# Projections moved into the normalisation's block, ternary weights made in an earlier stage, output stored by chunks

### What does this kernel compute?

```python
x = x + mamba(_layernorm(x), ...)
x = x + cross_attention(_layernorm(x), ctx, ctx, W_q, W_k, W_v, W_o)
x = x + decoder_block(_layernorm(x), ...)          # causal attention, then a mixture of experts
x = x + linear_attention(_layernorm(x), w_qkv, w_proj, b_proj)
x = x + one_weight_cross_attention(_layernorm(x), ctx, mask, W, b)
x = x + feed_forward(_layernorm(x), W1, b1, W2, b2)

def _layernorm(x, eps=1e-05):
    m = jnp.mean(x, axis=-1, keepdims=True)
    v = jnp.var(x, axis=-1, keepdims=True)
    return (x - m) / jnp.sqrt(v + eps)

def _ternary(w):
    scale = jnp.maximum(jnp.mean(jnp.abs(w)), 1e-08)
    w_t = jnp.clip(jnp.round(w / scale), -1.0, 1.0)
    return w + jax.lax.stop_gradient(w_t - w)

def feed_forward(x, W1, b1, W2, b2):               # W1 is 1024 x 256, W2 256 x 1024
    h = jax.nn.gelu(x @ _ternary(W1).T + b1, approximate=False)
    return h @ _ternary(W2).T + b2
```

### What was edited?

`norm` takes a list of tiles. TensorE runs through them behind its last variance, in the same block: a tile waits until its chunk is scaled, until its bank is free of the normalisation's means and variances, and, where it says so, until another tile has been taken. VectorE and ScalarE take the tiles behind their own part of the normalisation, and VectorE can run other steps between two of its tiles. Cross attention, linear attention, the second cross attention and the feed-forward hand their projections in this way, ordered by chunk. The ternary weights are loaded and made in linear attention, between its evictions, and stay until the feed-forward, whose two layers are one list. Each chunk of the output is stored once its last tile has been added.

```diff
+            if tiles:
+                pe.wait_ge(moved.sem, moved.at(16 * len(loads)))
+            for n, t in enumerate(tiles):
+                if n < NCH:
+                    if centre:
+                        pe.wait_ge(centred.sem, centred.at(n + 1))
+                elif n < 2 * NCH:
+                    pe.wait_ge(newton.sem, newton.at(n - NCH + 1))
+                else:
+                    old = n - 2 * NCH
+                    pe.wait_ge(taken[tiles[old].engine].sem, taken[tiles[old].engine].at(count[old]))
+                if t.chunk is not None:
+                    if affine:
+                        pe.wait_ge(normed.sem, normed.at((t.chunk + 1) * C))
+                    elif t.chunk < BY_POOL:
+                        pe.wait_ge(scaled.sem, scaled.at(t.chunk + 1))
+                    else:
+                        pe.wait_ge(scaled_dve.sem, scaled_dve.at(t.chunk - BY_POOL + 1))
+                if t.after:
+                    pe.wait_ge(went_by.sem, went_by.at(t.after))
+                if t.needs is not None:
+                    pe.wait_ge(taken[tiles[t.needs].engine].sem, taken[tiles[t.needs].engine].at(count[t.needs]))
+                multiply(pe, ps, t, n % 8).then_inc(summed.sem, 1)
...
+def take_tiles(eng, name, k, tiles, beside=()):
...
+    for n, t in enumerate(tiles):
+        if t.engine != name:
+            continue
+        eng.wait_ge(summed.sem, summed.at(n + 1))
...
+        t.take(eng, k.ps[0:t.rows, n % 8, 0:t.cols]).then_inc(taken.sem, 1)
+        own += 1
+        while went < len(beside) and beside[went][0] <= n:
+            if went:
+                eng.wait_ge(went_by.sem, went_by.at(went))
+            if beside[went][1]:
+                eng.wait_ge(taken.sem, taken.at(own))
+            beside[went][2](eng).then_inc(went_by.sem, 1)
+            went += 1
...
 (linear attention)
+        ones = k.sb("lones", [P, P], ctx=ctx)
+        steps(k, "chain", [("dve", lambda e: e.memset(ones[:], 1.0))])
...
+        SCALE = 13
+        tiles.insert(SCALE, Tile([(k.inv[:], s[:])], "dve", lambda e, bank: e.tensor_scalar(
+            r[:], bank, D / (D * FF), 1e-8, ALU.mult, ALU.max), cols=2, after=2))
+        beside = [(1, False, lambda e: e.tensor_reduce(s[:, 0:1], w1[:], AX.X, ALU.add, apply_absolute_value=True)),
+                  (3, False, lambda e: e.tensor_reduce(s[:, 1:2], w2[:], AX.X, ALU.add, apply_absolute_value=True)),
+                  (SCALE, True, lambda e: e.reciprocal(r[:], r[:]))]
+        later = ternary_steps(w1[:], r[:, 0:1], space[:]) + ternary_steps(w2[:], r[:, 1:2], space[:])
+        beside += [(SCALE + 2 * n, False, step) for n, step in enumerate(later)]
+        norm(k, X, XN, loads=[(w[:], a["lin_qkv"]), (wo[:], a["lin_proj"]), (bias[:], a["lin_bias"]),
+                              (same[:], a["same_head"]), (w1[:], a["ff_w1"]), (w2[:], a["ff_w2"])],
+             tiles=tiles, beside=beside)
...
 (feed-forward)
+        done = [first_layer(0)]
+        for h in range(NCH):
+            if h + 1 < NCH:
+                done.append(first_layer(h + 1))
+            second_layer(h, done[h])
+        norm(k, X, XN, loads=[(b1[:], a["ff_b1"]), (b2[:], a["ff_b2"])], tiles=tiles, out=out)
...
 (the block's SyncE part in norm)
+                if out is not None:
+                    for c in range(NCH):
+                        last = max(n for n, t in enumerate(tiles) if t.completes == c)
+                        sp.wait_ge(taken["dve"].sem, taken["dve"].at(count[last]))
+                        sp.dma_start(chunk(out, c), chunk(src, c)).then_inc(out_stored.sem, 16)
+                    sp.wait_ge(out_stored.sem, out_stored.at(16 * NCH))
```

More of the change, by code:

```diff
@@ L88, in load, with norm @@
     moved.passed(16 * len(pairs))
-def norm(k, src, dst, centre=True, eps=EPS, weight=None, bias=None, loads=(), later=(), later_in=None, fills=()):
+def norm(k, src, dst, centre=True, eps=EPS, weight=None, bias=None, loads=(), later=(), later_in=None, fills=(),
+         tiles=(), beside=(), out=None):
     nc, ps = k.nc, k.ps
@@ L100, in norm @@
     scaled, scaled_dve, normed, filled = k.sig("scaled"), k.sig("scaled_dve"), k.sig("normed"), k.sig("filled")
+    summed, taken, done, count = k.sig("summed"), signals_taken(k), *takes_of(tiles)
+    went_by, out_stored = k.sig("went_by"), k.sig("out_stored")
     affine = weight is not None
@@ L177, in _ @@
                         scale(c - 2)
+            take_tiles(dve, "dve", k, tiles, beside)
         @block.scalar
@@ L213, in _ @@
                     affine_chunk(c)
+            take_tiles(act, "act", k, tiles)
         @block.gpsimd
@@ L243, in norm, with __init__, signals_taken, takes_of @@
     filled.passed(len(fills))
+    summed.passed(len(tiles))
+    went_by.passed(len(beside))
+    out_stored.passed(16 * NCH if out is not None else 0)
+    for name in taken:
+        taken[name].passed(done[name])
 class Tile:
-    def __init__(self, products, engine, take, rows=P, cols=W, then=None):
+    def __init__(self, products, engine, take, rows=P, cols=W, then=None, chunk=None, after=0, needs=None,
+                 completes=None):
         self.products, self.engine, self.take, self.rows, self.cols = products, engine, take, rows, cols
-        self.then = then
+        self.then, self.chunk, self.after, self.needs, self.completes = then, chunk, after, needs, completes
+def signals_taken(k):
+    return {"act": k.sig("taken_act"), "dve": k.sig("taken_dve")}
+def takes_of(tiles):
+    done = {"act": 0, "dve": 0}
+    count = []
+    for t in tiles:
+        done[t.engine] += 1
+        count.append(done[t.engine])
+    return done, count
+def multiply(pe, ps, t, bank):
+    for i, (lhs, rhs) in enumerate(t.products):
+        mm = pe.matmul(ps[0:t.rows, bank, 0:t.cols], lhs, rhs, start=(i == 0), stop=(i == len(t.products) - 1))
+    return mm
+def take_tiles(eng, name, k, tiles, beside=()):
+    summed, taken, went_by = k.sig("summed"), k.sig("taken_" + name), k.sig("went_by")
+    own, went = 0, 0
+    for n, t in enumerate(tiles):
+        if t.engine != name:
+            continue
+        eng.wait_ge(summed.sem, summed.at(n + 1))
+        if t.after:
+            eng.wait_ge(went_by.sem, went_by.at(t.after))
+        t.take(eng, k.ps[0:t.rows, n % 8, 0:t.cols]).then_inc(taken.sem, 1)
[7 more added lines that the diff above has]
+            went += 1
 class Pending:
@@ L315, in _ @@
                 step(dve).then_inc(went_by.sem, 1)
+            if beside:
+                dve.wait_ge(went_by.sem, went_by.at(len(beside)))
             take_all(dve, "dve")
@@ L1267, in cross @@
         cx = k.sb("cx", [P, C, B * S2], ctx=ctx)
-        norm(k, X, XN, loads=[(cx[:], a["ctx"])] + [(t[:], a["cross_" + n]) for t, n in zip(w, "qkvo")])
         recip = k.sb("recip", [P, B * CPB * C, W], ctx=ctx)
@@ L1276, in cross @@
         for b, job in enumerate(jobs):
-            for m in range(C):
[L1278 to L1282, removed]
+            for h in range(CPB):
+                for m in range(C):
+                    prods = [(w[0][:, c, m * P:(m + 1) * P], XN[:, c, b * T + h * W:b * T + (h + 1) * W])
+                             for c in range(C)]
+                    tiles.append(Tile(prods, "act", copy_to(job.q[:, m, h * W:(h + 1) * W]), chunk=b * CPB + h))
+        for b, job in enumerate(jobs):
+            for m in range(C):
+                prods = [(w[1][:, c, m * P:(m + 1) * P], cx[:, c, b * S2:(b + 1) * S2]) for c in range(C)]
                 tiles.append(Tile(prods, "dve", dve_copy_to(job.kk[:, m, :]), cols=S2))
@@ L1285, in cross @@
             tiles.append(Tile(prods, "dve", dve_copy_to(job.v[0:S2, 0, :]), rows=S2, cols=D))
-        project(k, tiles)
+        norm(k, X, XN, loads=[(cx[:], a["ctx"])] + [(t[:], a["cross_" + n]) for t, n in zip(w, "qkvo")], tiles=tiles)
         pending = attention(k, jobs, S2, False, recip, 9, w[3], ctx)
@@ L1733, in run_tiles, with linear @@
         s.passed(2 * NT)
-def linear(k, a):
+def linear(k, a, w1, w2):
     nc, ps, X = k.nc, k.ps, k.X
@@ L1746, in linear @@
         same = k.sb("same_head", [P, P], ctx=ctx)
-        norm(k, X, XN, loads=[(w[:], a["lin_qkv"]), (wo[:], a["lin_proj"]), (bias[:], a["lin_bias"]),
-                              (same[:], a["same_head"])])
         q = k.sb("lq", [P, C, N], ctx=ctx)
@@ L1761, in linear @@
-        for h in range(NCH):
+        for h in range(NCH):
+            for t in range(h * W // P, (h + 1) * W // P):
+                x = [XN[:, c, t * P:(t + 1) * P] for c in range(C)]
+                tiles.append(Tile([(x[c], w[:, c, D:2 * D]) for c in range(C)], "act",
+                                  copy_to(kt[:, t, 0:D], ACT.Relu), cols=D, chunk=h))
+                tiles.append(Tile([(x[c], w[:, c, 2 * D:3 * D]) for c in range(C)], "dve",
+                                  dve_copy_to(vt[:, t, :]), cols=D, chunk=h))
@@ L1762, in linear @@
             for m in range(C):
```

(53 more changed lines are left out.)

### Where does the old version spend its time?

How to read it: one execution, slowest core, us unless ns; L and a number is a source line. 1 busy time by engine, 2 the same in 40 slices (tenths; PEclk the granted TensorE clock), 3 DMA queues, 4 the chain that set the end, 5 groups by cost and what they waited for, 6 DMA issues and landing times. The chain is left out here.

```text
span 2990.6 us, 38704 instructions
## 1 busy us (share of the span) xinstructions
PE 2374.3 (79%) x12420; PEld 1200.4 (40%) x12421; DVE 1957.9 (65%) x1762; ACT 1794.5 (60%) x2789; POOL 1311.3 (44%) x492
## 2 busy tenths in 40 slices
PE   5688888888868888888877667797787499868778
PEld 2344444444334444444435123223222355545333
DVE  4699999999669999999964657515913122233440
ACT  4799999999479999999951440270064211122330
POOL 2089998999508999999951110000000300020000
PEclk8899999999989999999996889898889699979889
DMA  2320001000133000100000400010012400010000
GB/s 77 90 76 28 25 29 39 28 25 28 41 88 77 28 25 29 39 28 28 25 20 3 113 36 1 9 40 11 1 34 88 174 21 21 20 43 9 28 0 28
DMA packets 59817, 116.17 MB, mean 39 GB/s; under 512 B 13619, under 2 KB 21811, under 8 KB 58304
## 3 DMA queue, kind: packets, MB, share of 16 engines
q1 hardware_dynamic: 51104, 103.72, 11.0%
q0 software_dynamic: 8608, 11.05, 1.3%
HBM read 86.92 MB, written 27.53 MB: 38 GB/s over the span
## 5 line engine op out<-in xcount | busy, mean ns | idle before, releaser
L838 POOL TENSOR_TENSOR hs<-hs,c_bc 128x2048 f32<-128x2048 f32 x256 | 1166.3, 4556 | 63.9 <-DVE hs L889 48.6
L889 DVE TENSOR_TENSOR_SCAN hs<-decays,ps 128x512 f32<-128x512 f32 x512 | 610.8, 1215 | 26.4 <-PE ps L916 8.0
L889 DVE TENSOR_TENSOR_SCAN hs<-decays,carry,ps 128x512 f32<-128x512 f32 x512 | 621.7, 1270 | 8.5 <-PE ps L916 7.7
L924 PE MATMUL ps<-hs,sel 128*64 128x512 f32 x2048 | 498.4, 608 | 15.4 <-POOL hs L838 15.1
L916 PE MATMUL ps<-ident,dbu_even 128*128 128x128 f32 x2048 | 294.9, 283 | 94.8 <-DVE hs L889 65.8
L916 PE MATMUL ps<-ident,dbu_odd 128*128 128x128 f32 x2048 | 294.9, 283 | 91.5 <-DVE hs L889 60.5
L852 ACT ACTIVATE decays<-delta_far,A 128x512 f32<-128x512 f32 x512 | 358.2, 712 | 10.3 <-DVE hs L889 10.2
L852 ACT ACTIVATE decays<-delta_near,A 128x512 f32<-128x512 f32 x512 | 356.4, 707 | 3.2 <-DVE hs L889 3.2
L860 ACT ACTIVATE dbu_odd<-du_turned,b_turned 128x512 f32<-128x512 f32 x512 | 357.1, 710 | 0.0
L860 ACT ACTIVATE dbu_even<-du_turned,b_turned 128x512 f32<-128x512 f32 x496 | 346.0, 710 | 0.0
L916 PEld LDWEIGHTS ps<-ident,dbu_odd 128*128 128x128 f32 x2048 | 221.1, 142 | 241.4 <-DVE hs L889 188.0
(11 more groups left out here) (260 smaller groups left out, 2664.3 us busy)
## 6 DMA issues: line engine op xcount, KB each, us to landing
c_bc<-c_rows SPq DMA_DIRECT2D x256, 128.0 KB, 2.8
o_rows<-osb SPq DMA_DIRECT2D x32, 256.0 KB
u_rows<-u SPq DMA_DIRECT2D x4, 1024.0 KB, 4.5
d_rows<-delta SPq DMA_DIRECT2D x4, 1024.0 KB, 4.2
delta_near<-d_rows SPq DMA_DIRECT2D x4, 1024.0 KB, 9.8
hs<-u_rows SPq DMA_DIRECT2D x4, 1024.0 KB, 6.5
delta_far<-d_rows SPq DMA_DIRECT2D x4, 1024.0 KB, 12.1
w_down<-in_expert_proj SPq DMA_DIRECT2D x1, 4096.0 KB, 36.6
```

Source lines behind the costliest of these rows:

```text
L838: pool.tensor_tensor(x, x, spread(c_bc[:, g, :], 4), ALU.mult).then_inc(weighed.sem, 1)
L889: dve.tensor_tensor_scan(hs[:, quad % RING, n, :], decays[:, s % RING, :], ps[:, DBU + s % RING, :], carry[:, at(i * GB, g), blk] if q els ...
L924: mm = pe.matmul(ps[lo:lo + DB, ACC + quad % 2 * 2 + j // 2, :], k.sel2[:, :], hs[:, quad % RING, j, :], start=False, stop=False, skip_gro ...
```

### What were the times without the change?

| what | us |
|---|---|
| median of 3 runs | 2994.42 (2988.17 to 2995.18) |
| the profiled execution's own time | 2993.08 |
| its span | 2990.6 |
| TensorE busy (matmuls) | 2374.3 (79%) |
| VectorE busy | 1957.9 (65%) |
| ScalarE busy | 1794.5 (60%) |
| GpSimd busy | 1311.3 (44%) |
| granted TensorE clock, whole execution | 0.923 of full speed |
| granted TensorE clock, 2840 to 2862 us | 0.73 |
| granted TensorE clock, 2862 to 2888 us | 0.77 |
| granted TensorE clock, 2888 to 2983 us | 1.00 |
| VectorE, absolute sums and ternary steps of both weights (L1961, L1962, L1940 to L1944) | 2.3 + 2.3 + 2.6 + 2.5 + 2.5 + 4.6 + 4.6 = 21.4 |
| VectorE, copies of linear attention's values (L339) | 6.8 |

### What happened to the run time?

Run time went down by 1.8%.

The kernel after takes 2939.11 us (median of 4 runs, 2935.81 to 2941.95) against 2994.14 us before (2988.17 to 2995.18): a ratio of 0.9816, 95% interval 0.9803 to 0.9828, 55 us less. That is 1.8% less, and the interval does not reach 1.

What follows compares the result with a forecast made beforehand. TensorE was taken to set the pace in the four changed stages, with a hole after each normalisation. Savings 20.8 + 2.7 + 1 + 8 + 7 + 8 + 3 = 50.5 us, from 2994.4 to 2944 us, range 2935 to 2957.

Steps and rivals of the forecast that it cites:

- 20.8 us of hole: Before the feed-forward's first layer: TensorE's gap after the last variance, 2848.15 to 2868.91 us, should close, saving 20.8 us.
- 2.7 of slow clock: Feed-forward's first layer: its 128 records took 57.74 us, should take 55 at 0.43 us each, saving 2.7 us.
- 1 between its layers: Feed-forward: 1 us between the first and second layer should go.
- The step that chunk 0 is already scaled when the last variance ends: Feed-forward: chunk 0 scaled by then and ternary steps made earlier, so the 20.8 us gap closes.
- Linear attention was forecast at 7 us: Linear attention: closing the gap between normalisation and projection, with its slow clock, was counted at 7 us.
- the store at 3: End of kernel: storing by chunks leaves 0.5 of 2 MB behind the last addition, saving about 3 us.
- The second cross attention: Second cross attention: closing the gap between normalisation and projection, with its slow clock, was counted at 8 us.
- small steps that only move: Stages ahead of the feed-forward: small memset blocks merely move and keep about 1 us each.
- Cross attention was forecast at 8 us: Cross attention: closing the gap between normalisation and projection, with its slow clock, was counted at 8 us.
- The slow clock behind a hole: After each normalisation's gap: matmuls run slowly (eight took 6.41 us against 3.64 later), costing two to three microseconds.
- 21 us of ternary steps fit between linear attention's evictions: Linear attention: 21.4 us of moved VectorE work beside 6.8 of copies should fit while TensorE is busy about 43 us.
- The feared way to slower: Merged stages never reach full clock; both feed-forward layers, 110 us of matmuls, run at half: 3054 us; slower had chance 0.02.

### Why was the prediction right, and where terms were off?

The main cause: TensorE, which sets the pace of these stages, had stood idle between a normalisation's last variance and the projection that follows, four times, because all engines had to meet at the end of the normalisation's block, and VectorE was still normalising the last two of four chunks there. With the projections alone put back into blocks of their own the kernel took 2971.2 us against 2939.1: 32 of the 55 us gained. Each of the four holes was then 5.5 us long; VectorE's work on these chunks filled 5.0 of them, and the meeting itself took 0.5. The second cause is that the ternary weights no longer stand on the path: with them alone put back ahead of the feed-forward's normalisation it took 2957.6 us, 18.5 more.

- The feed-forward was forecast at 20.8 us of hole, 2.7 of slow clock and 1 between its layers, 24.5 in all. In the two profiled executions, before and after, it became 24.8 us shorter. The step that chunk 0 is already scaled when the last variance ends held: the first layer follows it with no idle time.
- Linear attention was forecast at 7 us and gave 7.2; the store at 3, and gave 3.2.
- The second cross attention was the term that was most off: 8 us forecast, 9.5 between the two profiled executions. Its hole of 6.39 us closed, and the products behind it became 2.2 us shorter, 8.6 us in all. The forecast had kept about 1 us for small steps that only move; the mask steps that had stood in this hole lengthened no wait of TensorE in their new place (0.73 us ahead of the scores, 1.03 before).
- Cross attention was forecast at 8 us and gave 6.8 between the profiled executions. Its hole closed as forecast, and the memsets moved ahead of the normalisation lengthened the wait there by about the 1 us forecast (2.64 us of idle time ahead of the first mean, 1.35 before). The shortfall is the clock: the first eight means behind that wait took 5.15 us against 3.67 before. With only the ternary work put back they took 3.67 behind the same wait, and the stage was 8.3 us shorter than before. So this miss is scatter between executions rather than a wrong step.
- The slow clock behind a hole, put at two to three microseconds each, held between the profiled executions: the first projections took 2.8, 2.0, 2.2 and 2.6 us longer before. With the projections put back into blocks of their own, the holes being 5.5 us each, it was a little less: the same products took 1.5 to 2.6 us longer, 7.8 in four stages, and 7.5 of it went away when TensorE was given work in the holes that nothing used.
- That 21 us of ternary steps fit between linear attention's evictions held: TensorE was busy for 42.5 of 43 us there, and the stage became no shorter when the steps left it (108.5 against 108.7 us).
- The feared way to slower, merged stages that stay at half clock, did not happen: the feed-forward's layers ran at a granted clock of 1.00 throughout, from 2823 to 2934 us.

What the sum left out is the scatter of the code that nobody touched. Between the profiled executions the unchanged stages moved by -4.7 and +3.7 us, as much as a whole term of the sum. The measured 55.0 us is 4.5 more than the 50.5 forecast; 1 us of that is in the changed stages of the profiled executions, and the rest can't be given to a part of the change. The runs of either kernel spread by 6 to 7 us, so that the total came out this close is in part luck.

### What carries over to other kernels?

Where one engine sets the pace, look for the stretch in which it does nothing at each change of stage, and ask what the next instruction truly needs: here one chunk of four, not the end of all engines' work. A barrier's price on such an engine is its idle time plus what the clock loses behind it, here 5.5 and about 2 us for each of four. Of the 5.5 us only 0.5 was the meeting; the rest was other engines' work that the first product did not need. Work of an engine with slack cost nothing here, between that engine's own duties in a stage where the pacing engine never waited for it; read this from the pacing engine's idle time, and not from the busy shares.

### What did the runs show that was not expected?

Unchanged code took one of two times, several microseconds apart, by what the clock did behind one kind of wait. In the state space stage TensorE waits about 2.5 us for a transfer and then makes eight products. TensorE's timeline there, of the kernel before:

```profile
478.84 6.62 PE L906 MATMUL ps<-hs,diag_skip 128*128 128x512 f32 x8 [2.50 <-DMA hs<-u_rows]
```

and of the kernel after:

```profile
478.44 3.70 PE L991 MATMUL ps<-hs,diag_skip 128*128 128x512 f32 x8 [2.77 <-DMA hs<-u_rows]
```

The windows from 450 to 500 us have a granted clock of 0.93 before and 1.00 after. The same place took 6.72 us with the projections in blocks of their own. It took 3.70 where those blocks had extra products in the holes, and where only the ternary work was put back; these two kernels paid at the next place of this kind instead (6.59 and 6.63 us against 3.70 in the other three). The wait is alike each time, 2.3 to 2.8 us; whether the clock falls is not. Behind the first of these places the output projection of the first sequence began at 790.7 to 791.2 us, or at 795.3 to 796.1 where the clock had fallen. The whole stage ended at 1549.8 us in the kernel after, where the clock fell at neither place, and at 1554.5 to 1555.2 in the four kernels where it fell at one. The Trainium skill (TensorE: Matmul & The Clock Gate, section What's actually happening) says that the point at which the array goes over to the higher rate varies between runs. The traces agree that like code meets a different clock from one execution to the next, and here it is whether the clock falls at all, 3.70 against 6.6 us. So two executions can differ by 5 us in code that is the same, and a term of 3 us is to be read from its own stage.
